# Layer 2 of a four-layer cross-attention kernel: the top-32 search reads PSUM and runs in one stage with the attention

## The diff under test

The three stages of layer 2 become one, built like `attend_with_max`: 16 units, 816 steps, and 64 groups of the search (`w`), each 128 queries of two heads.

Search. TensorE writes a row tile for both heads (`a_row`, 512 keys, 13 a group), and VectorE takes MAX8 of pieces of 192, 192 and 128 straight from PSUM. No row is kept in SBUF. Then VectorE merges 304 candidates for the two heads in turn. GpSimd moves the flags to one partition by DMA. After the next group's 13 tiles VectorE reads them. For the case that a flag is up, TensorE always writes the 13 row tiles a second time ("refill"); VectorE copies and searches them only then, and only for the flagged head.

Attention. Each score tile of 512 columns is read by ScalarE a first time: `Relu` of -1e10 times the score, bf16, which is zero for keys at or above the threshold. TensorE takes this off the scores in PSUM by a product with a negative identity, and the exponential then gives zero for the others. From step `FIRST_KEPT` on, VectorE masks as before, in halves of 512. The exponential's bias is gone; the floor under the threshold is 70 in place of 100; padding is -1e27.

Where the row tiles stand in TensorE's order is set by a table. Each half step (one head) moves a place in it by 4 x 13 x (1.6 + 0.45) / 102 = 1.045 units; a fill has 1.6 units, a refill 0.45. 5.35 groups of it lie before the first step.

```diff
-def row_threshold(nc, kst_l, kmask_l, qst, top, ident, tag):
...
-def set_shift(nc, top, qst, ident, tag):
...
-def attend_to_top(nc, kst_l, kmask_l, vst_l, qst, ident, att, tag):
+def attend_to_top(nc, first_keys, first_loaded, kst_l, kmask_l, vst_l, qst, ident, att, tag):
...
+    PIECES = ((0, 192), (192, 384), (384, 512))
+    LEAD = 1.35
+    TURN_AT = 47
+    STEEP = 1e10
+    FILL_PACE, REFILL_PACE = 1.6, 0.45
...
+        items, paces = [("fill", 0, 0), ("fill", 0, 1)], [0, 0]
+        for w in range(ALL + 1):
+            if w < ALL:
+                items += [("fill", w, c) for c in range(2, NCH)]
+                paces += [FILL_PACE] * (NCH - 2)
+                items += [("heads", u, 0) for u in range(UNITS) if heads_group(u) == w]
+                paces += [0] * (len(items) - len(paces))
+            if w:
+                items += [("refill", w - 1, c) for c in range(NCH)]
+                paces += [REFILL_PACE] * NCH
+            if w + 1 < ALL:
+                items += [("fill", w + 1, c) for c in range(2)]
+                paces += [FILL_PACE] * 2
...
+            at = (QT + LEAD) * NCH * (FILL_PACE + REFILL_PACE) + q * (QT * NCH * (FILL_PACE + REFILL_PACE)) / (2 * KT)
+            return sum(1 for d in done_by if d <= at)
...
+        FIRST_KEPT = max(LAST_SEEK // 2, (UNITS - 2) * KT + TURN_AT) + 2
...
+            def wait_tile(n):
...
+                if what == "fill":
+                    pe.wait_ge(drained, w * NCH + c + 1)
+                elif what == "refill":
+                    pe.wait_ge(spare, w * NCH + c + 1)
...
+                    wait_tile(n - 2)
+                    for j in range(2):
+                        part = slice(64 * j, 64 * j + ROWS)
+                        last = pe.matmul(row[n % 2][:, j, 0:width(c)], qn[u % 2][part, i * P:(i + 1) * P],
+                                         kg[u // NQC % 2][part, c * CH:c * CH + width(c)], start=True, stop=True)
...
+            def scores(step, j):
...
+                    pe.wait_ge(exped, use - 2)
...
+                pe.matmul(score[use % 3][:, :], kg[u // NQC % 2][part, k * P:(k + 1) * P], qb[u % 2][part, :], start=True,
+                          stop=(step >= FIRST_KEPT), skip_group_check=True).then_inc(scored, 1)
+
+            def mask(step, j):
...
+                    pe.wait_ge(lowered, steep_uses(step, j) + 1)
+                    pe.matmul(score[use % 3][:, :], identn[:, :], under[(2 * step + j) % 3][:, :], start=False, stop=True,
+                              skip_group_check=True).then_inc(masked, 1)
...
+            def tick(step, j):
+
+                ahead = after(*after(step, j))
+                if ahead[0] < STEPS:
+                    scores(*ahead)
+                if j == 0 and step:
+                    sums(step - 1)
+                ahead = after(step, j)
+                if ahead[0] < STEPS:
+                    mask(*ahead)
...
+                for j in range(2):
+                    tick(step, j)
+                    seek(positions[2 * step + j], positions[2 * step + j + 1])
...
+            def lower(step, j):
...
+                    act.activation(under[(2 * step + j) % 3][:, :], score[use % 3][:, :], ACT.Relu,
+                                   scale=-STEEP).then_inc(lowered, 1)
...
+                    pool.dma_start(flat_flags[0:1, w % 2, j, :], flag[:, w % 2, j:j + 1]).then_inc(flags_moved, 16)
...
+            def tile_maxima(w):
+
+                for c in range(NCH):
+                    tile = row[use_of["fill", w, c] % 2]
+                    dve.wait_ge(filled, w * NCH + c + 1)
+                    for j in range(2):
+                        for k, (begin, end) in enumerate(PIECES):
+                            if begin < width(c):
+                                last = dve.max(cand[w % 2][:, j, c * len(PIECES) + k, :], tile[:, j, begin:end])
+                    last.then_inc(drained, 1)
+                    if w and c == READ_AT:
+                        read_flags(w - 1)
...
+                with dve.If(values[0] + values[1] > 0):
+                    for c in range(NCH):
+                        dve.wait_ge(refilled, w * NCH + c + 1)
+                        dve.tensor_copy(rows[:, :, c * CH:c * CH + width(c)],
+                                        row[use_of["refill", w, c] % 2][:, :, 0:width(c)]).then_inc(spare, 1)
...
+                with dve.Else():
+                    dve.sem_inc(spare, NCH)
...
+            for w in range(ALL):
+                tile_maxima(w)
+                for u in range(UNITS):
+                    if heads_group(u) == w:
+                        heads(u, use_of["heads", u, 0])
+                if w:
+                    decide(w - 1)
+                merge(w)
```

More of the change, by code:

```diff
@@ L36 @@
 NEG1 = -1e30
+NEG2 = -1e27
 LOWEST = -3e38
@@ L435, in row_threshold @@
     LINKS = 2 * ROUNDS - 1
-    READ_AT, DECIDE_AT = 1, 8
+    LEAD = 1.35
+    TURN_AT = 47
+    HEADS_AT = 6
+    READ_AT = 9
+    PROBS = 4
     SLACK = 5e-7
-    FLOOR = 100.0
-    assert NW * W == KPAD and CT * W == CH and 4 * LINKS + 3 < NW
+    FLOOR = 70.0
+    STEEP = 1e10
+    FILL_PACE, REFILL_PACE = 1.6, 0.45
     with ExitStack() as ctx:
         m = Memory(nc, ctx, tag)
[L442 to L459, removed]
-        block = ctx.enter_context(nc.Block())
@@ new lines, in turn @@
+            def turn(u):
+                use = turn_use(u)
+                pe.wait_ge(placed, u + 1)
+                if use >= 3:
+                    pe.wait_ge(exped, use - 2)
+                slot = score[use % 3]
+                pe.matmul(slot[:, :], identb[:, :], qn[u % 2][:, :], start=True, stop=False)
+                for i in range(QT):
+                    last = pe.matmul(slot[:, i * P:(i + 1) * P], place[:, i, :, :].rearrange("p s r -> p (s r)"),
+                                     identb[:, :], start=False, stop=(i == QT - 1))
+                last.then_inc(scored, 1)
@@ new lines, in heads @@
+            def heads(u, use):
+                pe.wait_ge(ob_ready, u + 1)
+                for i in range(2):
+                    last = pe.transpose(row[use % 2][:, 0, i * P:(i + 1) * P], ob[:, i * P:(i + 1) * P], ident[:, :])
+                last.then_inc(turned, 1)
+            def tick(step, j):
[7 more added lines that the diff above has]
+                    mask(*ahead)
@@ new lines, in _ @@
+            pe.wait_ge(cleared, 6)
+            pe.matmul(acc, zeros[:, 0:P], zeros[:, :], start=True, stop=True).then_inc(acc_zeroed, 1)
+            seek(0, positions[0])
+            turn(0)
+            scores(0, 0)
+            scores(0, 1)
+            mask(0, 0)
+            for step in range(STEPS):
+                u, k = step // KT, step % KT
+                if k == TURN_AT and u + 1 < UNITS:
+                    assert positions[2 * step] > use_of["refill", QT * (u + 2) - 1, NCH - 1] and step < FIRST_KEPT
+                    turn(u + 1)
+                for j in range(2):
+                    tick(step, j)
+                    seek(positions[2 * step + j], positions[2 * step + j + 1])
+                if step == (UNITS - 1) * KT + HEADS_AT:
+                    wait_tile(len(items) - 2)
+                    heads(UNITS - 2, len(items))
@@ L807, in load_first_keys @@
+            read_flags(ALL - 1)
+            decide(ALL - 1)
+            for step in range(FIRST_KEPT, STEPS):
+                for j in range(2):
+                    keep(step, j)
+                if step == (UNITS - 1) * KT + HEADS_AT:
+                    heads(UNITS - 2, len(items))
+            heads(UNITS - 1, len(items) + 1)
 def load_first_keys(sp, first_keys, first_loaded, kst_l, kmask_l):
```

556 lines of the change are left out of this document (255 added, 301 removed).

## The computation

```python
scores = jnp.einsum('bhsd,bhnd->bhsn', Q, K) / SCALE      # 16 heads, 1024 queries, 6404 keys
topk_scores, topk_indices = jax.lax.top_k(scores, 32)
sparse_weights = jax.nn.softmax(topk_scores, axis=-1)
sel_V = jnp.take_along_axis(V[:, :, None, :, :], topk_indices[..., None], axis=3)
context = jnp.einsum('bhsk,bhskd->bhsd', sparse_weights, sel_V)
```

## Where the time went without the edit

| | |
|---|---|
| median of 3 runs | 7711.63 us (7710.71 to 7717.09) |
| profiled execution, its own time | 7718.43 us |
| its span | 7716.6 us, mean granted TensorE clock 0.838 |
| busy over the span | TensorE 5880.6 us (76%), VectorE 6490.0 (84%), ScalarE 5289.6 (69%), GpSimd 758.9 (10%) |
| search stages of layer 2 | 2481.9 to 4105.9 us of the span |
| attention stage of layer 2 | 4105.9 to 5081.9 us |

### Profiler output for the unedited kernel

The page is one execution under the profiler, slowest core; times in us unless marked ns, Lnnn a source line. Parts: engine busy times, 40 slices in busy tenths (PEclk is TensorE's granted clock), DMA queues, the critical chain, the costliest instruction groups (busy, mean ns, idle before and its releaser), DMA issues. The chain is left out here.

```text
span 7716.6 us, 125069 instructions
## 1 busy us (share of the span) xinstructions
PE 5880.6 (76%) x45261; PEld 1967.1 (25%) x45261; DVE 6490.0 (84%) x11538; ACT 5289.6 (69%) x8801; POOL 758.9 (10%) x586
## 2 busy tenths in 40 slices
PE   5899997699995555525554777768888887999987
PEld 2222222122221111101110111125555443222223
DVE  5999983899993999999997999976566666999964
ACT  3699993499994555425555999965566553899992
POOL 2000000000000000000000000044345441000000
PEclk8899998799997555555557999989899887999998
DMA  7000002100000000000002000000000001000001
GB/s 240 22 12 18 16 5 65 47 18 16 13 10 22 9 9 9 9 4 9 9 5 52 18 14 6 2 31 9 15 12 10 15 9 46 11 17 11 18 3 49
DMA packets 112354, 176.45 MB, mean 23 GB/s; under 512 B 14817, under 2 KB 94725, under 8 KB 106750
## 3 DMA queue, kind: packets, MB, share of 16 engines
q1 hardware_dynamic: 111774, 168.91, 8.4%
HBM read 125.66 MB, written 43.21 MB: 22 GB/s over the span
## 5 line engine op out<-in xcount | busy, mean ns | idle before, releaser
L1048 DVE TENSOR_REDUCE a_partial<-a_row 128x2 f32<-128x988 f32 x2496 | 2751.4, 1176 | 37.6 <-PE a_row L911 25.8
L995 ACT ACTIVATE a_prob<-a_score 128x512 f32<-128x512 f32 x4896 | 2645.2, 594 | 40.5 <-PE a_score L924 32.8
L937 PE MATMUL a_acc<-a_prob,a_v_all 128*9 128x256 f32 x19584 | 1518.5, 382 | 0.6 <-ACT a_prob L995 0.6
L518 ACT COPY m_rows<-m_score 128x1536 f32<-128x1536 f32 (+1 forms) x640 | 760.7, 1250 | 846.2 <-DVE m_edge L569 691.7
L577 DVE MAX8 m_cand<-m_rows 128x8 f32<-128x192 f32 x4352 | 1213.9, 332 | 13.9 <-ACT m_rows L518 13.9
L497 PE MATMUL m_score<-m_kb,m_qb 54*128 54x512 bf16 (+1 forms) x1664 | 765.8, 607 | 416.9 <-ACT m_rows L518 349.8
L799 DVE SCALAR_TENSOR_TENSOR a_prob<-a_score,a_prob 128x1024 f32<-128x1024 f32 x816 | 924.9, 1207 | 42.4 <-ACT a_prob L775 42.4
L775 ACT ACTIVATE a_prob<-a_score,a_lower 128x1024 f32<-128x1024 f32 x816 | 865.9, 1111 | 89.5 <-PE a_score L716 39.0
L911 PE MATMUL a_row<-x_first_keys,a_qn 54*128 54x494 bf16 x2496 | 517.6, 412 | 105.6 <-DVE a_partial L1048 98.0
L716 PE MATMUL a_score<-a_qb,a_kg 54*128 54x512 bf16 x1632 | 318.5, 390 | 257.8 <-DVE a_prob L799 231.7
L924 PE MATMUL a_score<-a_qb,a_kg 54*128 54x512 bf16 x2448 | 467.4, 378 | 35.1 <-ACT a_prob L995 13.0
(11 more groups left out here) (312 smaller groups left out, 6141.6 us busy)
## 6 DMA issues: line engine op xcount, KB each, us to landing
kst<-kv_parts SPq DMA_DIRECT2D x48, 384.0 KB, 3.9
vst<-kv_va SPq DMA_DIRECT2D x48, 288.0 KB, 4.2
e_cb<-comb SPq DMA_DIRECT2D x25, 512.0 KB
a_v_all<-vst SPq DMA_DIRECT2D x3, 3672.0 KB
a_kg<-kst SPq DMA_DIRECT2D x36, 306.0 KB
x_first_keys<-kst SPq DMA_DIRECT2D x24, 306.0 KB
a_kg<-kst SPq DMA_DIRECT2D x36, 204.0 KB
qst<-q_parts SPq DMA_DIRECT2D x24, 256.0 KB, 3.9
```

The lines of the kernel that those rows point to most:

```text
L518: act.copy(rows[i][:, c * CH:c * CH + n], score[(i * NCH + c) % 2][:, 0:n]).then_inc(copied, 1)
L937: last = pe.matmul(acc[32 * g:32 * g + VW, :], v_all[:, k, u // NQC * 2 + j, :], prob[step % PROBS][:, j, :].rearrange("p (i s c) -> p s i ...
L995: act.activation(prob[step % PROBS][:, j, :], score[use % 3][:, :], ACT.Exp).then_inc(slot_out, 1)
L1048: dve.tensor_reduce(partial[:, u % 2, 2 * i:2 * i + 2, c], row[use % 2][:, :, 0:CW], AX, ALU.max).then_inc(reduced, 1)
```

## A guess before measuring

VectorE was taken to bound both search and attention, run one after the other. Overlapped, the stage's terms sum to 2237 us against 2599, 362 less: 7718.4 to 7356, median 7350 us, range 7190 to 7520.

## On the chip

Run time went down by 3.7%.

The changed kernel takes 7422.8 us (median of 4 runs, 7421.04 to 7430.03), the kernel before 7711.5: ratio 0.963, 95% interval 0.962 to 0.964. It is faster, inside the range and 73 us above the forecast. In the profiled execution layer 2's stage lasts 2302.1 us for 2599 before, and everything outside it 7419.6 - 2302.1 = 5117.5 us, as before (7716.6 - 2599.1). So the whole difference lies in the stage, 297 us.

What follows compares the result with a forecast made beforehand.

Steps and rivals of the forecast that it cites:

- VectorE's search: VectorE's work per group in layer 2's stage: 1.50 us a PSUM tile, 5.6 the merge, 26.6 us in all.
- That rival: VectorE becomes the bound: MAX8s from PSUM don't overlap, group 31.2 us, 76 us more, 7426; chance 0.08.
- ScalarE: ScalarE's four passes in an attention step (two heads, 128 keys): 2.15 us a step; one table load in the stage.
- TensorE's order and the refill burst: Steps beside the search: 2.16 us outside a burst, 2.89 in one, 0.7 a group for stops; 2.37 a step.
- the first rival: ScalarE alone sets the pace, 2.15 us a step, switches and bursts hidden: 160 us less, 7190; chance 0.2.
- Second searches: Flagged units searched again in three places, all engines waiting: 64 us in the head start, 2 x 63.5 later.
- Head start: Search alone before attention begins: 148 us plus a fallback of 64; first exponential some 215 us after the stage begins.
- The tail: The last 53 steps, masked by VectorE: 1.24 us a step, 66 us, then 3 for the end.
- The sum: Layer 2's whole search and attention stage: 2237 us against 2599 before, 362 less.
- the steady part: The long middle with attention beside the search: 747 steps at 2.37 us, 1770 us.
- The slower rival: TensorE granted 1.2 GHz in the middle too: 4.1 us a step, kernel some 8640 us; chance 0.05.

Runs made afterwards that it cites:

- the two experiments on TensorE's load: Two kernels: changed kernel without refills and second searches, 7027.5 us; changed kernel without TensorE's mask product, 7266.5 us.
- refills on demand: Changed kernel, but TensorE loads a tile's two flags and jumps over its 13 refills where neither is set: 7680, 7694, 7806 and 7818 us.
- masks to the end: Changed kernel with the last 53 steps masked by ScalarE's pass and TensorE's product instead of by VectorE: 7435.4 us.
- two added products: Changed kernel with two more 128 x 512 TensorE products, into an unread bank, in each of the last 52 steps: 7424.1 us.

## Review

### Why the prediction was right, and what it mis-sized

- **VectorE's search.** A PSUM tile takes 1.46 us (1.50 predicted), the merge 6.1 (5.6), and it is busy 502.69 of the changed kernel's 600 us from 2892 to 3492, which are 19.55 groups: 25.7 a group (predicted 26.6, 0.5 of it the decision's). It is not the bound: it waits 253.5 us for tiles. That rival falls.
- **ScalarE.** Without refills ScalarE sets the pace at 2.14 us a step: my 2.15. One table load in the stage, as said.
- **TensorE's order and the refill burst.** Predicted 2.37 a step and 1.5 a unit, 2.40 together; measured 2.41, and in the form that was said: 2.05 to 2.27 while filling (2.16), about 2.7 in a burst (2.89), with stops of 0.5 and more at the decision (0.7). Changes of shape 0.08 to 0.13 as read from layer 0. This is where the first rival (7190) fails, and the two experiments on TensorE's load show it.
- **Second searches.** Three, at the places named, 64 us each (2604.6 to 2668.8 the first); measured 65 by leaving them out. In the stretch 3490 to 3820 two of them cost 330 - 308 / 4.04 x 2.41 = 146 us for my 127. TensorE comes back from each at 1.2 GHz and stays there for 42 and 30 us (from 3636 and from 3740), at 1.6 times the step: some 27 us (an estimate), enough for the 19.
- **Head start.** 207.5 us for 215.
- **The tail**, the term that failed: 53 steps at 1.24 and the end 3, 69 us; measured 99.9. I had priced VectorE's two passes (1.29 for both in the trace) and TensorE's products at 2.4 GHz, and not asked whether the clock holds there. At 1.2 GHz a step is 1.80 to 1.88. The trace shows the cause: TensorE is busy 98%, its sums last 1.04 us for 0.62, and VectorE waits. No experiment made the tail faster, though: both that kept it at 2.4 GHz did so by adding work, and gained nothing.
- **The sum.** The stage was 65 us longer than 2237: tail 31, second searches 18, the steady part 8, head start -7, and 15 at the last decision and the turn. The last decision's 3 us stop and the low clock after it stand in the row from 4630. The other 8 us are in how I went to the median: I took off 6.8 us for the profiled execution being above it, and this one (7421.4) is not.

The slower rival (TensorE at 1.2 GHz in the middle) had 0.05. The changed kernel stays clear of it, but less surely than that: refills on demand fell into it for about half of the stage, and the kernel without refills for its first 130 us.

### What to carry to other kernels

When TensorE becomes the bound, price its order, not its products: each change of shape is about 0.1 us, and work issued "whether used or not" is on the path. Before that ask of each stretch which clock it will have; a stretch that TensorE fills nearly without pause can still stand at 1.2 GHz, and here a step then took 1.6 times as long. A rare slow path that stops all engines is worth counting on the real input: three of 64 tiles cost as much as the whole refill burst.

### What the runs showed of the hardware

- TensorE's clock does not follow from how busy the engine is: 0.50 at 96% busy for 300 us (refills on demand), 0.51 at 98% (the tail), 1.00 at 92% (masks to the end) and at 97% (two added products). The Trainium skill (TensorE: Matmul & The Clock Gate, What's actually happening) tells of a throttle that activity releases; these rows disagree with it in so far as nearly unbroken activity of this mix did not release it for up to 300 us. Neither slow stretch holds refill bursts, and the tail no mask products; but the tail masked to the end holds no bursts either and stood at 1.00. What makes the difference stays open.
- The same stream can hold either level: without refills it ran at 0.50 for some 130 us from its first step, busy 97%, and at 1.00 after; on demand at 1.00, at 0.50 for some 14 us after a stop of 1.48 us (3045), and at 0.50 for 300 us after one of 1.50 us (3163). The changed kernel, in the 54 us around its stop of 3.01 us, has 0.91, some 10 us at 1.2 GHz, with refills in them.
- MAX8s read PSUM at the pace of SBUF: 0.243 us apart for pieces of 192, 192 and 128, where the slope of the earlier trace rows gives 0.24.
- A load of two registers and a jump, with the waits that go with it, costs TensorE some 0.8 us on average (2.20 for 2.14 us a step, both at a clock of 1.00), and stopped it for up to 1.5 at once; VectorE for up to 2.0.
